# Score maxima turned in 32x32 blocks by VectorE, and carried into the query stack by four transfers per head group

### What does this kernel compute?

```python
q = layernorm(q, ln_g, ln_b) * SCALE          # per head; k likewise, without SCALE
attn = softmax(einsum('bhnd,bhmd->bhnm', q, k), axis=-1)
out = einsum('bhnm,bhmd->bhnd', attn, v)
x = x + out @ Wp.T + bp
x = x + ffn(layernorm(x))                      # sigmoid(xr Wr) * (relu(xk Wk)**2 Wv)
```

### What does the change do?

VectorE turns the maxima itself: `split_maxima` writes the parts in the order (part, pair of heads, block of 128 rows), and `dve.transpose` turns each 32x32 block of the 128x32 tile. Rows of one head then lie in four blocks of 32 partitions, and four transfers, one for each, bring them into the query stack in pieces of 32 elements. The target `ct` has two halves. `maxima_transposed` and `maxima_copy` and all their calls are gone; TensorE's score units now wait for VectorE's reads alone, and `attend` waits once per group, for all four transfers. SyncE waits for `xb_ready` before it loads x.

```diff
-        cs = sb("cs", [P, J, 2, 4])
-        ct = sb("ct", [8, T])
+        cs = sb("cs", [P, 4, 2, J])
+        ct = sb("ct", [P, 2, SLOT])
...
             def place_maxima(t, par, gr):
-                wait(sp, ct_copied, GROUPS * t + gr + 1)
-                for g in range(2):
-                    sp.dma_start(xq[ROW_MAX:ROWS, par, 2 * gr + g, :].bitcast(F32),
-                                 ct[4 * g:4 * g + 4, :]).then_inc(max_placed[g], 16)
+                wait(sp, ct_ready, GROUPS * t + gr + 1)
+                rows = xq[ROW_MAX:ROWS, par, 2 * gr:2 * gr + 2, :].bitcast(F32)
+                for q in range(4):
+                    sp.dma_start(rows.rearrange("p g (j q s) -> p (g j) q s", q=4, s=SLOT)[:, :, q, :],
+                                 ct[SLOT * q:SLOT * q + SLOT, gr % 2, :]).then_inc(max_placed, 16)
...
+                    sp.wait_ge(xb_ready, t + 1)
                     load_x(t + 2, par)
...
-                    if u == 0:
-                        wait(pe, ct_copied, m)
-                        if gr == 0:
-                            pe.wait_ge(stacked, 16 * 12 * (t + 1))
-                            if par == 0:
-                                pe.wait_ge(kt_copied, 5 * (b + 1))
-                            else:
-                                pe.wait_ge(keys_odd, 64 * (b + 1))
-                    if u >= 2:
-                        pe.wait_ge(b_read, UNITS * m + u - 1)
+                    if u == 0 and gr == 0:
+                        pe.wait_ge(stacked, 16 * 12 * (t + 1))
+                        if par == 0:
+                            pe.wait_ge(kt_copied, 5 * (b + 1))
+                        else:
+                            pe.wait_ge(keys_odd, 64 * (b + 1))
+                    wait(pe, b_read, UNITS * m + u - 1)
                     j, g = u // 2, 2 * gr + u % 2
...
-            def maxima_transposed(m):
-                pe.wait_ge(cs_ready, m + 1)
-                for j in range(J):
-                    last = pe.transpose(ps_b[0:8, 0, P * j:P * j + P], cs[:, j].rearrange("p g q -> p (g q)"), ident)
-                last.then_inc(ct_ready, 1)
...
-                    if k in (0, 2):
-                        pe.wait_ge(max_placed[k // 2], 16 * (GROUPS * t + gr + 1))
+                    if k == 0:
+                        pe.wait_ge(max_placed, 64 * (GROUPS * t + gr + 1))
...
-            def maxima_copy(m):
-                for placed in max_placed:
-                    wait(act, placed, 16 * m)
-                act.wait_ge(ct_ready, m + 1)
-                nc.scalar.activation(ct[:, :], ps_b[0:8, 0, :], ACT.Copy).then_inc(ct_copied, 1)
...
-            def split_maxima(m):
+            def split_maxima(m, gr):
                 dve.wait_ge(b_read, UNITS * (m + 1))
-                by_head = nmax[:, :, :].rearrange("p j q -> p (j q)")
-                high, low = (cs[:, :, :, :].rearrange("p j g (a s) -> p (j g a) s", s=2)[:, :, s] for s in range(2))
+                by_head = nmax[:, :, :].rearrange("p j (g a) -> p a g j", g=2)
+                high, low = (cs[:, s:4:2, :, :] for s in range(2))
                 dve.tensor_copy(high.bitcast(F32R), by_head).then_inc(c_steps, 1)
-                dve.wait_ge(c_steps, m + 1)
-                dve.tensor_tensor(low.bitcast(F32R), by_head, high, ALU.subtract).then_inc(cs_ready, 1)
+                dve.wait_ge(c_steps, 2 * m + 1)
+                dve.tensor_tensor(low.bitcast(F32R), by_head, high, ALU.subtract).then_inc(c_steps, 1)
+                wait(dve, max_placed, 64 * (m - 1))
+                dve.wait_ge(c_steps, 2 * m + 2)
+                dve.transpose(ct[:, gr % 2, :], cs[:, :, :, :].rearrange("p i g j -> p (i g j)")).then_inc(ct_ready, 1)
```

More of the change, by code:

```diff
@@ L162, in xattn_ffn @@
         qt_ready, qh_ready, ql_ready, stacked = sems("qt_ready qh_ready ql_ready stacked")
-        b_ready, b_read, c_steps, cs_ready, ct_ready, ct_copied = sems(
-            "b_ready b_read c_steps cs_ready ct_ready ct_copied")
-        max_placed = sems("max_placed0 max_placed1")
+        b_ready, b_read, c_steps, ct_ready, max_placed = sems("b_ready b_read c_steps ct_ready max_placed")
         a_ready, e_ready, o_ready, o_copied, on_t_ready, o_steps, on_ready = sems(
@@ L457, in one_round @@
                     out_projection(t - 1, 1)
-                maxima_transposed(GROUPS * t + 1)
                 if prepare:
@@ L472, in one_round @@
                 weigh_values(t, par, 1)
-                maxima_transposed(GROUPS * t + 2)
                 if finish:
@@ L490, in one_round @@
                 weigh_values(t, par, 2)
-                maxima_transposed(GROUPS * t + 3)
                 if finish:
@@ L512, in one_round @@
                 weigh_values(t, par, 3)
-                if prepare:
-                    maxima_transposed(GROUPS * (t + 1))
                 values_transposed(t, 3)
@@ L528, in _ @@
             score_units(0, 0, 0, 0, 0, UNITS - 1)
-            maxima_transposed(0)
             pe.wait_ge(w_rest_in, 16)
@@ L680, in one_round @@
                 o_copy(t, 0)
-                maxima_copy(GROUPS * t + 1)
                 if prepare:
@@ L693, in one_round @@
                 o_copy(t, 1)
-                maxima_copy(GROUPS * t + 2)
                 if finish:
@@ L710, in one_round @@
                 o_copy(t, 2)
-                maxima_copy(GROUPS * t + 3)
                 if finish:
@@ L725, in one_round @@
                 o_copy(t, 3)
-                if prepare:
-                    maxima_copy(GROUPS * (t + 1))
             act.dma_start(w[:, :, WK:WV + 1, :], weights[:, :, WK:WV + 1, :]).then_inc(wkv_in, 16)
@@ L739, in _ @@
             norm1(1, 1)
-            maxima_copy(0)
             rounds(act, one_round)
@@ L936, in one_round @@
                 maxima(m, 6, 7)
-                split_maxima(m)
+                split_maxima(m, 1)
                 if new_keys:
@@ L959, in one_round @@
                     maxima(m + 1, 2, 7)
-                split_maxima(m + 1)
+                split_maxima(m + 1, 2)
                 if prepare:
@@ L974, in one_round @@
                 maxima(m + 2, 2, 7)
-                split_maxima(m + 2)
+                split_maxima(m + 2, 3)
                 if new_keys:
@@ L983, in one_round @@
                     maxima(m + 3, 0, 7)
-                    split_maxima(m + 3)
+                    split_maxima(m + 3, 0)
                 if finish:
@@ L1043, in _ @@
             maxima(0, 0, UNITS - 1)
-            split_maxima(0)
+            split_maxima(0, 0)
             rounds(dve, one_round)
```

### What does the profiler show before the change?

The page is one execution under the profiler, slowest core; times in us unless marked ns, Lnnn a source line. Parts: engine busy times, 40 slices in busy tenths (PEclk is TensorE's granted clock), DMA queues, the critical chain, the costliest instruction groups (busy, mean ns, idle before and its releaser), DMA issues.

```text
span 561.3 us, 7134 instructions
## 1 busy us (share of the span) xinstructions
PE 445.1 (79%) x1968; PEld 277.0 (49%) x1968; DVE 318.7 (57%) x914; ACT 273.9 (49%) x519; POOL 106.6 (19%) x137
## 2 busy tenths in 40 slices
PE   1516867899789589997989489996999489979837
PEld 1314443446356355565456345564466346645524
DVE  5793336437964456549954276459945285454141
ACT  3204334526665266728473266538364386356333
POOL 5332000101712200304411201214221201210210
PEclk9955688789899989999899689999999799979958
DMA  6013405010503305110505105200405132100101
GB/s 232 1 30 82 149 34 114 5 48 2 114 3 115 106 2 114 52 36 1 113 1 162 57 1 113 87 1 22 93 1 177 40 70 44 40 4 1 39 0 37
DMA packets 18610, 32.87 MB, mean 59 GB/s; under 512 B 2416, under 2 KB 8944, under 8 KB 18184
## 3 DMA queue, kind: packets, MB, share of 16 engines
q1 hardware_dynamic: 16736, 27.15, 18.5%
q0 software_dynamic: 1040, 3.67, 2.0%
q10 hardware_dynamic: 816, 1.84, 0.9%
HBM read 7.40 MB, written 4.19 MB: 21 GB/s over the span
## 4 chain that ended last, share of the span: by engine, by line
PE 56%; DVE 16%; DMA 11%; ACT 9%; issue 5%; SPq 2%; POOL 0%; DVEq 0%; ACTq 0%; POOLq 0%
PE ps_w L287 17%; DMA xq<-ct 8%; PE ps_b L351 7%; PE ps_w L422 6%; PE ps_o L387 5%; PE ps_o L384 4%; PE ps_a L372 4%; PE ps_w L317 3%; ACT e L623 3%; PE ps_w L280 3%; DVE nmax L881 2%; PE ps_a L376 2%; DMA aux_sb<-aux 2%; PE ps_b L358 2%; DVE qn L824 2%
## 5 line engine op out<-in xcount | busy, mean ns | idle before, releaser
L881 DVE TENSOR_REDUCE nmax<-ps_b 128x2 f32<-128x308 f32 x256 | 110.1, 471 | 104.7 <-PE ps_b L351 100.1
L623 ACT ACTIVATE e<-ps_a 128x512 f32<-128x512 f32 x160 | 84.8, 609 | 37.5 <-PE ps_a L372 32.3
L351 PE MATMUL ps_b<-kb,xq 98*128 98x308 f32 x256 | 88.5, 408 | 12.5 <-DVE nmax L881 8.5
L372 PE MATMUL ps_a<-xq,kb 102*128 102x512 f32 x128 | 49.9, 473 | 39.0 <-DMA xq<-ct 30.0
L351 PEld LDWEIGHTS ps_b<-kb,xq 98*128 98x128 f32 x256 | 49.4, 202 | 54.3 <-DVE nmax L881 33.5
L1068 POOL TENSOR_TENSOR nm<-mv,minus_one 128x4 f32<-128x4 f32 x17 | 3.3, 195 | 305.5 <-DVE mv L798 305.5
L372 PEld LDWEIGHTS ps_a<-xq,kb 102*128 102x128 f32 x128 | 23.9, 205 | 55.4 <-issue 24.2
L627 ACT ACTIVATE osb<-ps_o 128x512 f32<-128x512 f32 x32 | 19.1, 597 | 59.8 <-PE ps_o L387 59.8
L422 PE MATMUL ps_w<-xk,w 128*128 128x512 f32 x64 | 37.8, 723 | 6.2 <-DVE ql L830 3.2
L384 PE MATMUL ps_o<-e,vr 128*128 128x512 f32 x64 | 38.2, 682 | 0.7 <-ACT e L623 0.7
L287 PE MATMUL ps_w<-w,x1t 128*128 128x256 f32 x128 | 36.2, 435 | 3.0 <-DVE vr L841 2.6
(11 more groups left out here) (120 smaller groups left out, 735.5 us busy)
## 6 DMA issues: line engine op xcount, KB each, us to landing
xq<-qh SPq DMA_DIRECT2D x64, 128.0 KB, 2.4
x_in<-x SPq DMA_DIRECT2D x9, 512.0 KB, 3.6
xq<-ql SPq DMA_DIRECT2D x32, 128.0 KB, 2.4
kb<-kb SPq DMA_DIRECT2D x4, 1020.0 KB
out<-rt POOLq DMA_DIRECT2D x7, 512.0 KB, 3.4
kr<-kr SPq DMA_DIRECT2D x4, 408.0 KB
w<-weights ACTq DMA_DIRECT2D x1, 1024.0 KB, 9.7
xq<-ct SPq DMA_DIRECT2D x64, 8.0 KB
```

The source lines that it names most:

```text
L351: pe.matmul(ps_b[:, u % 2, 0:2 * M].rearrange("p (a m) -> p a m", a=2), xq[0:ROW_MAX, par, g, P * j:P * j + P], kb[0:ROW_MAX, par, g, :, 0:M],
L372: done = pe.matmul(ps_a[:, n % 3, :], kb[0:ROWS, par, h // 2, h % 2, 0:M0], xq[0:ROWS, par, h // 2, :], start=True, stop=True)
L623: nc.scalar.activation(e[:, n % 10, :], ps_a[:, n % 3, :], ACT.Exp).then_inc(e_ready, 1)
L881: dve.tensor_reduce(nmax[:, u // 2, 2 * (u % 2):2 * (u % 2) + 2], ps_b[:, u % 2, 0:2 * M].rearrange("p (a m) -> p a m", a=2), AX_X, ALU.ma ...
```

### What were the times without the change?

| what | value |
|---|---|
| time, median of 3 (lowest to highest) | 562.74 us (554.32 to 564.06) |
| the profiled execution: time, span | 563.04 us, 561.3 us |
| mean granted clock of TensorE | 0.898 |
| TensorE busy (matmul) | 445.1 us (79%) |
| VectorE, ScalarE, GpSimd busy | 318.7 (57%), 273.9 (49%), 106.6 us (19%) |
| chain that ended last: TensorE, VectorE, DMA, ScalarE | 56%, 16%, 11%, 9% |
| of the chain: the transfer xq<-ct, the transposes L358 | 8%, 2% |

### What happened to the run time?

Slower: a run takes 0.69% more time than it did.

The kernel after took 562.11 us (median of 37 runs, 556.92 to 567.49), the kernel before 559.31 us (37 runs, 552.71 to 564.89). The ratio after to before is 1.0069, with a 95% interval of 1.0047 to 1.0091: the change made the kernel a little slower, by 0.7%. The three runs of before that stood ahead of the prediction had given 562.74 us.

A forecast was written before the change was run, and what follows sets the result against it. Bound where the change acts: TensorE's program-order work and, in key-copying rounds, the maxima's transfer, by turns. Per two rounds 3.0 + 0.6 - 0.4 + 0.5 = 3.7 us; four times, 15; a quarter lost, 11: from 562.74 to 551 us, range 541 to 561.

The forecast's parts named there:

- TensorE's 0.5 us in six of eight groups, 3.0 us per two rounds: Four TensorE transposes removed per group save 0.5 us in six of two rounds' eight groups, 3.0 us.
- ScalarE's copy, 0.6 us on the chain per two rounds: One removed ScalarE copy of the maxima per two rounds stands on the chain of waits and gives 0.6 us.
- "Maxima that are ready earlier do not shorten" the wait behind the copies: In key-copying rounds the copies set the maxima transfer's 10.64 us wait, so two of eight groups give nothing.
- the forecast's own term for an earlier start of the copies: In rounds that copy keys, the key copies can start about 0.5 us earlier, counted once per two rounds.
- The further issues, "off TensorE": Two more transfer issues per group, 0.594 us each, off TensorE, with no cost in the sum.
- VectorE's 0.2 us in two places: The added VectorE operation, estimated at 0.18 us, takes back perhaps 0.2 us in two places per two rounds, 0.4 us.
- The rival, that the four transfers land later and become the last wait everywhere, at 598 us: Later landing costs 1.1 us in each of 32 groups, about 598 us; slower by over 2% given 0.10.

### Why was the prediction wrong?

The forecast was 551 us, 2% faster, in a range of 541 to 561 us. The kernel took 562.11 us against 559.31 us before, 0.7% slower. (562.74 us less the forecast's gain of 11 us is 551.7 us.)

The words: the kernel works in eight rounds (0 to 7) of four head groups (0 to 3). The even rounds copy keys; the odd ones don't. The split is VectorE's last operation on a group's maxima before they are turned. A group's attention begins with its first matmul of `ps_a`, which waits for the transfers of its maxima.

**The main cause.** Most of the time taken off TensorE and ScalarE lay in waits, and the one path that the quicker turning did shorten was lengthened again by the two further transfers. When four TensorE transposes per group were put back into the kernel after, 20.2 us of busy time, it took 562.16 us, the same median (its granted clock was higher, 0.909 against 0.897 on average, which may hide some 2.5 us, an estimate from how the time of the kernel after goes with its clock from run to run). In the rounds that copy keys the wait of group 1 for its transfers, behind the copies, ends last. Before the first copy SyncE issues the maxima of group 0. From the split of these maxima to the first key copy it took 3.94 us before and 3.65 us after, in round 4: 1.59 us less until the first transfer, 1.31 us more for four issues instead of two. With two of the four left out in group 0 alone the copies started 1.34 us earlier still, and the kernel took 554.83 us, 1.1% less than after (ratios to the kernel before of 0.9955 and 1.0069).

**TensorE's 0.5 us in six of eight groups, 3.0 us per two rounds: this step failed.** The chain of waits names the transposes, but only as the work that TensorE happened to do while something else was under way. In the odd round they filled the wait for VectorE to empty a bank (0.35 us idle stands there now); the time from the first group's attention to the second's is 16.98 us before and after, in rounds 3 and 5. The place where the time goes with them lies in an even round: from the end of the split of group 3 to its attention it takes 5.66 us with the transposes, in the kernel before and with them put back, and 5.32 us without. Round 4 before, then after:

```profile
342.50 0.18 DVE L891 TENSOR_TENSOR cs<-nmax,cs 128x16 fp32r<-128x16 f32 x1
...
348.33 0.63 PE L372 MATMUL ps_a<-xq,kb 102*128 102x512 f32 x2
```

```profile
341.26 0.18 DVE L863 TENSOR_TENSOR cs<-nmax,cs 128x16 fp32r<-128x16 f32 x1
...
346.76 0.63 PE L363 MATMUL ps_a<-xq,kb 102*128 102x512 f32 x2
```

That is 0.3 us where 3.0 us had been forecast.

**ScalarE's copy, 0.6 us on the chain per two rounds: not a steady gain.** The chain names the copy in group 2 of an even round, round 4. In rounds 2 and 6 it takes 3.98 us from the end of the split to the attention in the kernel before, and 3.98 to 3.99 us with the transposes and the copy taken out of it: nothing came back. In round 4 it took 5.33 us before and 3.99 us without them; the granted clock averaged 0.81 of its higher level, 2.4 GHz, over that stretch before, and 1.00 without them. What the copy was worth on average isn't shown.

**"Maxima that are ready earlier do not shorten" the wait behind the copies: half right.** It holds for group 1, whose transfers stand behind the copies: with two of its four transfers left out, the ratio to the kernel before was 1.0055, within the interval of the change itself. It misses group 0, whose transfers stand ahead of the copies: there earlier maxima do shorten the wait, as the forecast's own term for an earlier start of the copies allows. With the turning taken out of the kernel before, and its two transfers kept, the copies started 1.7 to 2.2 us earlier than before, 7.7 us in four rounds, and the kernel took 544.53 us, 2.1% less (interval 1.35% to 2.9%).

**The further issues, "off TensorE": priced rightly at 0.6 us each, put in the wrong place.** They were treated as free because TensorE doesn't do them. SyncE does, in order, and the key copies come behind them in that order. The 0.5 us that the copies were to start earlier came out at 0.05 to 0.6 us (0.3 us on average of the four rounds); with two issues it was 1.6 us in round 4.

**VectorE's 0.2 us in two places: right in size, one place short.** The operation takes 0.211 us, and two of the four stretches of the odd round grew from 12.59 to 12.83 and from 21.62 to 21.84 us. In the even round the time from the split of group 2 to its attention grew too, from 3.98 to 4.21 us. Added alone to the kernel before it made it slower by 1.0% (0.3% to 1.8%; by the medians, 559.70 against 558.32 us, by 0.2%), so that it alone may cover the 0.7%.

**The rival, that the four transfers land later and become the last wait everywhere, at 598 us: not so.** In the steady odd rounds the four land in time. In the first round, and in the last, which prepares nothing, the wait shows. In the first it took 5.58 us before and 6.79 us after from the split of group 3 to its attention. The last round, timeline of the kernel before, then of the kernel after, its group 1:

```profile
493.50 1.13 PE L372 MATMUL ps_a<-xq,kb 102*128 102x512 f32 x3 [1.31 <-DMA xq<-ct]
```

```profile
494.17 1.22 PE L363 MATMUL ps_a<-xq,kb 102*128 102x512 f32 x2 [2.85 <-DMA xq<-ct]
```

TensorE's idle time there grew from 1.31 to 2.85 us, mostly by TensorE coming to it earlier: from the split to the attention it took 3.61 us before and 4.13 us after. The 1 us more in flight that the rival assumed stood in no row; from the end of the last issue to the attention it took 0.68 us before and 1.15 us after.

TensorE had the highest busy share before, 79%. The Trainium skill, Perfetto Trace Analysis, section Identifying the Most-Contended Engine, says that the matmul busy share is not a good measure of how close TensorE is to its roofline, and takes the share of the weight loads, beside another measure, instead. By that share TensorE stood at 49%, behind VectorE with 57%. The runs fit that order: 20.2 us of TensorE's work put back did not change the median, and VectorE's 0.21 us showed in three of the eight groups of two rounds.

**What stays open.** Two rounds gain some 0.6 us (0.34 us in group 3, 0.3 us by the copies) and lose some 0.65 us (0.22 us in three groups), an estimate from the stretches above. So the steady rounds come out even, and the first and last rounds lose some 1.7 us (1.2 and 0.5 us, each in one execution). That does not add up to the measured 0.7% (3.9 us of 559.31), and what the rest is isn't shown. The granted clock is a candidate: its mean was 0.908 in 40 runs of the kernel before on the experiments' chip, 0.897 in 39 runs of the kernel after, and 0.898 in twelve runs on the experiments' chip of the kernel after with two transfers left out in group 1. The profiled executions show one stretch of it. Windows from 57 to 112 us, the first round, of the kernel before, of the kernel after, and of the kernel after with TensorE's transposes put back (length, busy us and instructions of PE, PEld, DVE, ACT, POOL, granted clock, DMA share, GB/s):

```profile
57.00:112.00 55.00, 43.84 (x170) 23.35 (x170) 25.27 (x74) 22.29 (x42) 1.57 (x4) 0.81 0.28 77
```

```profile
57.00:112.00 55.00, 41.81 (x138) 23.08 (x138) 24.39 (x73) 19.15 (x36) 1.57 (x4) 0.72 0.28 76
```

```profile
57.00:112.00 55.00, 42.28 (x160) 22.54 (x160) 24.85 (x75) 19.01 (x36) 1.57 (x4) 0.79 0.29 76
```

In this window the clock changes between its two levels, 1.2 and 2.4 GHz; its average was 0.81 before, 0.72 after and 0.79 with the transposes back. Of the eight profiled kernels it was 0.79 to 0.86 in the three with TensorE's transposes and 0.72 to 0.75 in the five without. It does not follow TensorE's idle time ahead of group 1 there: 4.31 us with two transfers (0.72), 4.87 us with VectorE's transpose added to the kernel before (0.86), 3.49 us before and 6.10 us after. What the lower clock costs the whole kernel isn't shown.

### What carries over to other kernels?

A chain of waits names who was working, not what would get shorter: before work is counted as a gain, look at what the engine would meet next if the work were gone, and whether that is ready. An operation of an engine that is off the path still has a place in some queue; look at what stands behind it there. Here two small issues of 0.63 us, ahead of a large copy in four of the rounds, weighed 1.1%, while 20 us of TensorE's busy time put back left the median where it was.

### What did the runs show of the hardware?

- From the issue of the first key copy to the first attention that waits behind the copies it took 17.3 us (kernel before, first round) to 23.4 us (round 6 of the kernel after with two of four transfers left out in group 1), with 19.7 us in round 4 of that same run. The copies are the same each time, so a difference of a few us in this wait between two executions says little; the start of the copies says more: 3.66, 3.65 and 3.65 us behind group 0's split in rounds 2, 4 and 6 of the kernel after.
- SyncE's issue of a small transfer took 0.63 us with nothing under way, and behind the key copies up to 2.85 us in the kernel after (3.71 us before). The Trainium skill, DMA: Bandwidth & Descriptors, section Issuing engines are not separate DMA queues, calls the time to initiate a DMA "usually small relative to the DMA itself". This trace has the other case: in the last round the fourth issue ended 1.15 us before the attention that waited for the transfers began, so an issue of 0.63 us is not small beside such a transfer. Ahead of the key copies four such issues took 2.64 us, and a copy of 1,020 KB waited for them.
